# Stacking transfers of an attention stage: twelve on one queue, or six on each of two

**Profiler page.** How to read it: one execution, slowest core, us unless ns; L and a number is a source line. 1 busy time by engine, 2 the same in 40 slices (tenths; PEclk the granted TensorE clock), 3 DMA queues, 4 the chain that set the end, 5 groups by cost and what they waited for, 6 DMA issues and landing times. The chain is left out here.

```text
span 4092.8 us, 47190 instructions
## 1 busy us (share of the span) xinstructions
PE 2907.0 (71%) x14488; PEld 1735.8 (42%) x14488; DVE 2516.1 (61%) x7322; ACT 1468.1 (36%) x2843; POOL 1004.0 (25%) x866
## 2 busy tenths in 40 slices
PE   0005558886898778876888688868887899799334
PEld 0003344554455444553555444544554455455223
DVE  3445765776567566757476747664775356454688
ACT  0001213453345424542355235523453345255111
POOL 0344423112312232114121412232211000100455
PEclk9997769998789879987899699968988999799556
DMA  2434433223232142215131414232322011110220
GB/s 58 88 50 65 90 85 47 68 47 81 49 64 55 37 94 55 63 20 109 32 85 17 98 31 102 23 87 42 70 47 62 16 47 32 47 32 16 52 62 20
DMA packets 178433, 229.56 MB, mean 56 GB/s; under 512 B 42980, under 2 KB 134670, under 8 KB 178126
## 3 DMA queue, kind: packets, MB, share of 16 engines
q1 hardware_dynamic: 154958, 178.49, 15.9%
q0 software_dynamic: 23168, 47.49, 11.1%
HBM read 137.75 MB, written 25.17 MB: 40 GB/s over the span
## 5 line engine op out<-in xcount | busy, mean ns | idle before, releaser
L1144 ACT ACTIVATE probs<-pc 128x512 f32<-128x512 f32 (+3 forms) x1536 | 735.7, 492 | 1241.6 <-PE acc L1050 621.8
L834 POOL DMA_INDIRECT feats<-table,idx x724 | 716.5, 990 | 1815.2 <-DVE agg L1370 1189.1
L1427 DVE CUSTOM_DVE_ANT_0 ring_m<-ring_m,mask_max 128x128 f32<-128x128 f32 (+3 forms) x1024 | 498.6, 498 | 558.2 <-PE ring_m L994 542.9
L1034 PE MATMUL pc<-qs,ks 128*128 128x512 f32 (+3 forms) x1536 | 685.8, 454 | 109.1 <-ACT qs L1121 80.9
L994 PE MATMUL ring_m<-ks,qs 96*128 96x512 f32 (+3 forms) x1536 | 632.0, 444 | 142.3 <-issue 61.4
L1050 PE MATMUL acc<-probs,values 128*64 128x512 f32 (+3 forms) x3072 | 631.1, 535 | 0.0
L1431 DVE TENSOR_REDUCE mrow<-ring_m 128x1 f32<-128x512 f32 x512 | 350.8, 685 | 252.1 <-PE ring_m L994 238.5
L1034 PEld LDWEIGHTS pc<-qs,ks 128*128 128x128 f32 x1536 | 305.4, 200 | 355.9 <-ACT probs L1144 175.0
L994 PEld LDWEIGHTS ring_m<-ks,qs 96*128 96x128 f32 x1536 | 330.3, 222 | 226.8 <-DVE mrow L1427 93.1
L1050 PEld LDWEIGHTS acc<-probs,values 128*64 128x64 f32 x3072 | 198.9, 145 | 277.8 <-issue 231.6
L863 POOL TENSOR_TENSOR outs<-outs,pad 128x1024 f32<-128x1024 f32 x32 | 68.2, 2131 | 1003.3 <-DVE outs L1462 1003.2
(11 more groups left out here) (252 smaller groups left out, 4445.5 us busy)
## 6 DMA issues: line engine op xcount, KB each, us to landing
adj<-in_adj SPq DMA_DIRECT2D x128, 512.0 KB, 4.6
qs<-parts_h SPq DMA_DIRECT2D x192, 128.0 KB
qs<-probs SPq DMA_DIRECT2D x96, 128.0 KB
qs<-parts_l SPq DMA_DIRECT2D x96, 128.0 KB
feats<-table,idx POOLq DMA_INDIRECT x724, 4.6
x_d<-x SPq DMA_DIRECT2D x16, 512.0 KB, 4.2
ks<-parts_h SPq DMA_DIRECT2D x64, 128.0 KB, 2.4
scratch<-in_x SPq DMA_DIRECT2D x8, 512.0 KB, 6.3
```

The lines of the kernel that those rows point to most:

```text
L834: nc.gpsimd.indirect_dma_start(feats[h][:, slot - h * HALF[0], :], None, table[:, :], bass.IndirectOffsetOnAxis(ap=idx[:, t, slot:slot + 1 ...
L1034: last = nc.tensor.matmul(pc[k % 2][:, 0:w], ks[:, n, cols(j)], qs[p // 2 % 2][:, n, s0:s0 + w], start=True, stop=not own)
L1144: nc.scalar.activation(probs[k % PROBS][:, 0:w], pc[k % 2][:, 0:w], ACT.Exp, scale=SCALE).then_inc(pr_ready, 1)
L1427: nc.vector.tensor_tensor_reduce(out=src[:, 0:w], in0=src[:, 0:w], in1=mask_max[:, HALF_N - w:], scale=1.0, scalar=-3.4e38, op0=ALU.add, o ...
```

**Timings so far.**

- time, median of 3 runs: 4115.43 us (4094.01 to 4141.44)
- profiled execution: time, span: 4094.43 us, 4092.8 us
- TensorE busy (matmul): 2907.0 us, 71% of the span
- VectorE busy: 2516.1 us, 61%
- ScalarE busy: 1468.1 us, 36%
- GpSimd busy: 1004.0 us, 25%
- mean granted TensorE clock: 0.859 of full speed

**Reference program.**

```python
x = x + _L0_gnn_ref(adj, _layernorm(x), ...)       # max over up to 25 neighbours, then a matmul
x = x + _L0_ffn_ref(_layernorm(x), ...)            # 32 routed experts
x = x + _L1_gnn_ref(_layernorm(x), adj, adj, ...)  # graph attention
x = x + _L1_ffn_ref(_layernorm(x), ...)            # below

def _L1_ffn_ref(x, hl_w, hl_b, wq, wk, wv, gate_w, ...):   # nh 4, d 32, ne 4
    sx = jnp.einsum('bsh,ndh->bnsd', x, hl_w) + hl_b[None, :, None, :]
    q = jnp.einsum('bnsd,neod->bneso', sx, wq)
    k = jnp.einsum('bnsd,nod->bnso', sx, wk)
    v = jnp.einsum('bnsd,nod->bnso', sx, wv)
    scores = jnp.einsum('bnesd,bntd->bnest', q, k) * d ** 0.5 + causal
    att = jax.nn.softmax(scores, axis=-1)
    qkv = jnp.einsum('bnest,bntd->bnesd', att, v)
    ...   # gate over the experts, layer norms, a small feed-forward part
```

**Change tried.** The keys' transfers and those of expert 0's queries are divided: heads 0 and 1 stay with the sync engine (six transfers), heads 2 and 3 are issued by ScalarE (six transfers). ScalarE's issues stand at the start of slot 6 (keys) and of slot 8 (queries), each behind a wait for VectorE's low part of the second half. The stacks of experts 1 to 3 stay whole on the sync engine.

```diff
+SHARED = ("k", 1), ("q", 0, 1)
...
                     def stack(job, dst, pattern):

                         maps_taken(sp, job)
-                        for n in range(NH):
+                        for n in range(NH // 2 if job in SHARED else NH):
                             for g, part in enumerate(parts(splits.index(job[:-1]))[half] for half in pattern):
                                 sp.dma_start(dst[0][D * g:D * (g + 1), n, :].bitcast(F32),
                                              part[D * n:D * (n + 1), :].bitcast(F32)).then_inc(dst[1], 16)
...
+                    def stack_rest(job):
+
+                        maps_taken(act, job)
+                        dst, done, pattern = (ks, stacked[0], (0, 0, 1)) if job[0] == "k" else (qs[0], stacked[1], (0, 1, 0))
+                        for n in range(NH // 2, NH):
+                            for g, part in enumerate(parts(splits.index(job[:-1]))[half] for half in pattern):
+                                act.dma_start(dst[D * g:D * (g + 1), n, :].bitcast(F32),
+                                              part[D * n:D * (n + 1), :].bitcast(F32)).then_inc(done, 16)
+
                     for slot in range(SLOTS_ALL):
                         k = slot - HEAD
+                        for job in maps_jobs(slot - 1) if maps is not None and slot else []:
+                            if job in SHARED:
+                                stack_rest(job)
```

**Predicted.** VectorE and TensorE alternate from the first maximum, so a later start is paid in full. Loop 6 x 3, plus 4 for batch one, minus 3.5 for the last: 18.5 us slower, 4134 us, range 4098 to 4165 us.

**After the run.** Change in run time: +0.99%.

The kernel became slower: 4159.16 us median of 18 runs (4127.74 to 4183.53), against 4112.82 us for the kernel before, ratio 1.0099, 95% interval [1.0077, 1.0122]. On 4113 us that is 41 us, 32 to 50. VectorE and ScalarE were busy as long as before: VectorE 2518.6 us after 2516.1, ScalarE 1467.9 after 1468.1. So neither has more work; what they lost is waiting. TensorE was busy 2927.1 us after 2907.0 with the same products to compute, at a granted clock of 0.853 after 0.859.

What follows compares the result with a forecast made beforehand.

Steps and rivals of the forecast that it cites:

- the chain and its prices: Before the maxima: six issues delay ScalarE's copy; VectorE loses 4.5 us, then 1 to 2 more, against 3.4 us of slack.
- the six batches of the loop: Second to seventh batch, stage before the first maximum: about 3 us lost in each.
- The six issues: Keys' transfer issues in ScalarE's ordered stream: about 0.6 us each, about 3.6 us together.
- the first batch: Stage before the first maximum in batch one: no slack, so about 4 us lost.
- the gain of the last batch: Stage before the first maximum in the last batch: with 12.4 us of idle time, about 3.5 us gained.
- stacking the queries in 6.5 us on two queues: Queries' transfers before the maxima: about 6.5 us instead of 8.4, not halved, as transfer engines were already 0.94 busy.
- two of its cases: Whole kernel's time: within 1%, chance 0.73, and slower by over 1%, chance 0.21.

**Why the prediction was right in sign and short in size.**

**The main cause is ScalarE's order of work.** The keys' six transfer issues stand in ScalarE's stream ahead of its copies of the queries, and VectorE's subtractions wait for those copies. VectorE's wait for ScalarE's copies of the queries rose from 5.3 to 55.3 us over the program, its wait for the products of the maxima fell by 22.2 us, and the stage of the stacks, from VectorE's last subtraction of the keys to its first maximum, lost 27.0 us over eight batches. With every transfer back on the sync engine and ScalarE merely held for 4.59 us in those two places, the kernel took 4159.67 us, 0.92% over the kernel before on the same chip, like the change. With the keys alone split it took 4163.21 us (0.80% over); with the queries alone split 4118.69 us, and with both split but the keys' issues behind ScalarE's copies 4124.60 us, neither different from before within its interval of a third of a per cent either way. So neither the second queue nor the contention of transfers cost the time that these runs can resolve; the place in the stream did.

**Right: the chain and its prices.** The prediction said that ScalarE's copy would wait for six issues, that VectorE's first subtraction would lose about 4.5 us, the second copy 1 to 2 us more, and that the 3.42 us that VectorE had idled would not cover it: about 3 us lost for each of the six batches of the loop (the second to the seventh). Measured there: 4.78 us later for the first subtraction and 7.05 us for the second in the second batch, counted from VectorE's last subtraction of the keys, and 3.1 to 4.0 us lost per batch, 21.8 us for the six where 18 were forecast. The six issues took 3.92 us where 3.6 were assumed. One reading was slightly off without effect: 987.99 us is the start of ScalarE's copy in the second batch, which ends at 988.59.

**Too small: the first batch.** It was put at 4 us and lost 6.62 us. There VectorE had no slack (0.16 us idle before its first maximum), so both waits count in full: 5.21 us for the first copy and 3.30 us for the second. The 1 to 2 us that the chain of the second copy adds were counted in the loop and left out here.

**Too large: the gain of the last batch.** A gain of 3.5 us was forecast and 1.46 us came. Of the 3.5, 1.9 us were to come from stacking the queries in 6.5 us on two queues instead of 8.4 on one; for the rest the prediction gives no working. Measured, only the issuing got shorter: 8.28 us on one queue, 5.29 us on two. The first maximum came 10.81 us after the first query issue before and 11.04 us after the change. The gain came ahead of that: the first query issue followed VectorE's last subtraction of the keys after 8.81 us instead of 10.50, since it no longer stood behind twelve issues of the keys on the same queue. The transfer engines' load fits this; the stretch from the first query issue to the first product in the last batch, before and after (window, length, five pairs of busy time and count, granted clock, busy share of the transfer engines, GB/s):

```profile
3541.91:3552.24 10.33, 0.00 (x0) 0.03 (x1) 0.00 (x0) 0.00 (x0) 0.00 (x0) 0.56 0.95 235
```

```profile
3597.28:3607.90 10.62, 3.85 (x20) 3.36 (x20) 2.58 (x4) 1.21 (x4) 0.00 (x0) 0.66 0.97 234
```

They were 0.95 busy with one queue and 0.97 with two, and moved 235 and 234 GB/s. The Trainium skill's page "DMA: Bandwidth & Descriptors" says in its section "Issuing engines are not separate DMA queues" that transfers begun by different engines run on the same 16 transfer engines and that issuing on several saves only the issuing time; these two rows agree. The engines were not full of queries alone: a store of 512 KB to HBM (`mixed_d<-adj`), issued by the sync engine right ahead of the queries' twelve transfers of 128 KB, shares them in both kernels. Without it the second queue might have been worth more; no run moved it.

**The sum.** The forecast was 18.5 us slower: 18 for the loop, 4 for the first batch, 3.5 back in the last. The stage measured 21.8 + 6.6 - 1.5 = 27.0 us (by the unrounded terms). So the sign and the mechanism were right and the stage was put 8.5 us too low. The rest of the measured 41 us has no term in the prediction: that the time still lies in the stated range, 4098 to 4165 us, is owed to the range's width. And 0.99% slower lies so close to the border of 1% between two of its cases, with an interval across it, that which of them came true is chance.

**What stays open.** The time rose by 41 us (32 to 50), so some 14 us (5 to 23) of it are outside the stage. In the two traces the main loops of scores, from the first to the last score of each batch, sum to 2609.1 us before and 2631.3 us after. But these loops differ as much within one execution. The first two batches of the kernel before:

```profile
616.12:957.80 341.68, 297.71 (x1551) 170.12 (x1551) 217.21 (x645) 161.39 (x319) 75.48 (x73) 0.94 0.25 50
1041.42:1394.91 353.49, 311.05 (x1550) 173.74 (x1551) 217.39 (x645) 161.30 (x319) 74.46 (x73) 0.89 0.26 48
```

The same work took 341.68 us at a granted clock of 0.94 and 353.49 us at 0.89. The kernel with the keys' issues moved behind the copies, which has no stall, summed to 2657.7 us in its trace, more than the changed kernel. Single traces can't tell whether the change lowers the clock in these loops.

Repeated executions tell more. On one chip the mean granted clock was 0.856 over 31 executions of the kernel before, and 0.850 over the 20 executions of the two variants that keep the stall (ScalarE merely held, only the keys split); the changed kernel's own 18 gave 0.850 too. The two variants without the stall gave 0.856 (only the queries split) and 0.853 (keys' issues behind the copies). The stalled stage alone doesn't lower the mean so far: 32 us more of it, even at 0.50, the lowest granted clock in a row here, would give 0.853. Over the 31 executions of the kernel before, 0.01 less of clock went with about 34 us more time; by that, 0.003 of clock is worth about 10 us, an estimate that comes near the 14 us. So the stall and a lower clock outside the stage went together. Why they do isn't shown.

**What to carry to other kernels.**

A transfer issue on a compute engine is work in that engine's stream, here 0.65 us each for the keys and 0.90 us each for the queries in the second batch (3.92 and 5.38 us for six), and whatever stands behind it waits; before moving issues, look at which engine reads what the issuer makes next, and put the issues behind that. Then compare the transfer engines' busy share in the stretch: in the last batch, at 0.95, a second queue only shortened the issuing, while the keys' stretch of the second batch, 0.76 busy at 171 GB/s with one queue, left some room. A delay counts against the idle time at the next meeting of the engines, batch by batch, not against the mean busy share.

**What the runs showed of the hardware that was not expected.**

The median time from issue to landing of the low parts of the keys rose from 2.4 us with one queue to 4.6 us (sync engine) and 4.7 us (ScalarE) with two, while the rate in the keys' stretch of the second batch rose only from 171 to 189 GB/s: issued side by side, each transfer lands later. And with the granted clock of the first six main loops of the kernel before between 0.89 and 0.94, a loop of equal work varied by 15 us (338.4 to 353.5 us) inside one execution, half of what the change cost the stage in all.
